# Part of the linear attention moved five phases later, and elementwise work moved to GpSimd, in a fused macaron block

### What does this kernel compute?

```python
x = x + 0.5 * ffn(LN(x))      # in truth: softmax attention, 16 heads of 16, then Wo, L2 norm, Wff, L2 norm, exact gelu
x = x + attn(LN(x))           # linear attention: 8 heads, (q k^T) v without softmax, with biases
x = x + 0.5 * ffn(LN(x))
# ffn: attn = softmax(q k^T / sqrt(D)); z = l2(out @ Wo); z = gelu(l2(z @ Wff))
```

### What does the change do?

The tables of places are new in every entry, with a table FIRST for phases 4 to 8, a table SECOND for phases 9 to 13, and PLAIN left for phases 0, 14 and 15. One lead per kind of step becomes one lead per kind and table. For sequences 3 to 7, xn2, gram, T, VK, G and H are still made in phases 4 to 8; then x1 (1 MB), H and the bias go to DRAM, and in phases 9 to 13 they are loaded again, xn2 is computed a second time (xn3), and xt2, xbias and y are done there. GpSimd multiplies w by its two norm factors ahead of the gelu, which becomes one ScalarE instruction per 8 row tiles (per 4 in the last stage); the residual sum x1 moves from one VectorE instruction to two GpSimd ones. The copy of xn_T goes to VectorE in the tables PLAIN and SECOND.

```diff
+    NOW = 3
+    LATER = B - 2
+    LATE = ("load_x1", "load_h", "xn3", "xt2", "xbias", "y", "save_y")
...
+    def name(p):
+        if p < 0 or p == PHASES:
+            return "START" if p < 0 else "TAIL"
+        if 1 <= p <= B:
+            return "LINEAR" if p <= NOW else "FIRST"
+        return "SECOND" if B < p <= PHASES - NOW else "PLAIN"
...
+                elif kind in LATE and p > B:
+                    put(at + place, kind, p - LATER, i)
...
+                elif kind == "save_x1":
+                    sp.wait_ge(x1_done, chunk(p, CHUNKS - 1))
+                    sp.dma_start(tokens(x1s[p]), xr[:]).then_inc(stored, 16)
+                elif kind == "load_x1":
+                    sp.wait_ge(stored, stored_before((kind, p, i)))
+                    sp.dma_start(xr[:], tokens(x1s[p])).then_inc(xr_loaded, 16)
+                elif kind == "save_h":
+                    sp.wait_ge(H_act, nth("act", "H", p, 0))
+                    sp.wait_ge(bias_dve, p + 1)
+                    sp.dma_start(hs[p], H[:].rearrange("p c d -> p (c d)")).then_inc(h_saved, 16)
+                    sp.dma_start(bs[p], biasw[:]).then_inc(h_saved, 16)
...
+                    for t in range(NT)[c]:
+                        nc.gpsimd.tensor_scalar(wb[:, t, 0:D], wb[:, t, 0:D], ssw[:, t:t + 1], unorm[:, t:t + 1],
+                                                ALU.mult, ALU.mult).then_inc(w_scaled, 1)
+                elif kind == "x1":
+                    rows = slice(i * CT, (i + 1) * CT)
+                    pool.wait_ge(gelu_done, chunk(p, i))
+                    nc.gpsimd.tensor_scalar(wb[:, rows, 0:D], wb[:, rows, 0:D], 0.5, 0.0, ALU.mult, ALU.add
+                                            ).then_inc(x1_half, 1)
+                    pool.wait_ge(xr_loaded, xr_count("load_xr", p))
+                    pool.wait_ge(x1_half, chunk(p, i))
+                    nc.gpsimd.tensor_tensor(xr[:, rows, :], xr[:, rows, :], wb[:, rows, 0:D], ALU.add
+                                            ).then_inc(x1_done, 1)
...
-                    act.wait_ge(norm_step, (p + i + 1) * 5)
-                    for c in range(NT)[norm_cols(p, i)]:
-                        last = nc.scalar.activation(wb[:, c, 0:D], wb[:, c, 0:D], ACT.Gelu,
-                                                    scale=gsc[:, c:c + 1])
-                        if c % CT == CT - 1:
-                            last.then_inc(gelu_done, 1)
+                    c = norm_cols(p, i)
+                    act.wait_ge(w_scaled, p * NT + c.stop)
+                    nc.scalar.activation(wb[:, c, 0:D], wb[:, c, 0:D], ACT.Gelu
+                                         ).then_inc(gelu_done, (c.stop - c.start) // CT)
...
-                elif kind == "x1":
-                    dve.wait_ge(xr_loaded, (p + 1) * 16)
-                    dve.wait_ge(gelu_done, chunk(p, i))
-                    rows = slice(i * CT, (i + 1) * CT)
-                    nc.vector.scalar_tensor_tensor(out=xr[:, rows, :], in0=wb[:, rows, 0:D], scalar=0.5,
-                                                   in1=xr[:, rows, :], op0=ALU.mult, op1=ALU.add
-                                                   ).then_inc(x1_done, 1)
...
+                elif kind == "xt" and (kind, p, i) not in ON_ACT:
+                    if p >= 1:
+                        dve.wait_ge(filled["qk"], nth("pe", "qk", p - 1, 7))
+                        dve.wait_ge(filled["v"], nth("pe", "v", p - 1, 3))
+                    nc.vector.tensor_copy(XT[:, i, :].rearrange("p (b n) -> p b n", b=NB), ps).then_inc(xt_out["dve"], 1)
...
                 elif kind == "y":
-                    pe.wait_ge(H_act, nth("act", "H", p, 0))
+                    if at_once(p):
+                        pe.wait_ge(H_act, nth("act", "H", p, 0))
+                    else:
+                        pe.wait_ge(h_loaded, 32 * kept(p))
```

More of the change, by code:

```diff
@@ L3 @@
 from contextlib import ExitStack
+TABLES = {
+    "START": {
+        "ln_stats": (15.67, 15.74, 15.87, 16.24, 16.75, 16.8, 18.98, 20.19),
+        "ln_aggr": (17.75,),
+        "ln_rstd": (23.46,),
+        "xn": (18.36, 50.42, 50.87, 52.06, 53.06, 54.43, 54.84, 61.39),
+        "xt": (32.37, 44.65),
+        "qk": (63.58, 74.79, 83.73, 85.35),
+        "v": (96.05, 111.34, 128.73),
+        "setup": (78.46,),
+        "weights": (67.85, 100.89, 104.81, 108.14),
+        "stack0": (43.4,),
+        "load_xp": (47.7,),
+    },
+    "PLAIN": {
+        "recip": 4.79,
+        "av": 9.08,
+        "av_next": 1.92,
+        "z": 4.09,
+        "u": (9.42, 12.1, 16.99, 22.37, 30.02, 41.56, 44.7, 56.94),
+        "u_norm": (60.34,),
+        "w_norm": (67.99,),
+        "gelu": (72.03,),
+        "x1": (70.9, 75.88, 76.12, 89.65),
+        "ln_stats": (16.72, 18.07, 26.19, 28.73, 30.22, 30.54, 32.18, 34.76),
+        "ln_aggr": (31.53,),
+        "ln_rstd": (44.19,),
+        "xn": (38.61, 39.51, 40.52, 40.65, 44.94, 46.6, 54.06, 57.98),
+        "xt": (69.1, 72.35),
+        "qk": (76.96, 82.86, 86.07, 90.87, 18.55, 26.9, 32.63, 36.04),
+        "v": (119.55, 125.01, 129.06, 4.46),
+        "load_xp": (27.62,),
+        "stack1": (86.98,),
+        "load_xr": (43.65,),
+        "stack2": (156.4,),
+        "stack3": (158.62,),
+        "stack0": (203.76,),
+        "store": (164.73,),
+    },
+    "LINEAR": {
+        "recip": 3.86,
+        "av": 8.47,
+        "av_next": 1.84,
+        "z": 4.29,
+        "u": (8.58, 9.4, 11.32, 13.84, 17.3, 21.0, 21.95, 23.04),
+        "u_norm": (25.9,),
+        "w_norm": (26.98,),
+        "gelu": (32.08,),
+        "x1": (33.32, 34.06, 34.35, 37.04),
+        "ln2_stats": (36.01, 38.66, 39.01, 39.03, 39.29, 43.85, 44.36, 45.99),
+        "ln2_aggr": (38.84,),
+        "ln2_rstd": (42.97,),
+        "xn2": (39.65, 40.48, 41.16, 41.54, 41.55, 41.99, 44.27, 44.72),
+        "gram": (52.66, 58.38),
+        "xt2": (66.46, 102.13),
+        "T": (63.63,),
+        "VK": (71.26,),
+        "G": (77.15,),
+        "H": (90.18,),
+        "xbias": (105.13, 111.44, 117.73, 118.24),
+        "y": (105.55, 114.51, 117.83, 121.05),
+        "ln_stats": (6.09, 7.82, 8.06, 10.5, 11.44, 14.5, 15.84, 16.99),
+        "ln_aggr": (15.75,),
+        "ln_rstd": (21.98,),
+        "xn": (16.51, 21.0, 24.19, 27.17, 28.44, 32.56, 35.07, 36.73),
+        "xt": (44.35, 46.37),
+        "qk": (78.81, 82.64, 86.81, 97.08, 16.38, 27.98, 36.77, 42.43),
+        "v": (109.98, 126.75, 129.28, 7.87),
+        "load_xp": (88.56,),
+        "stack1": (141.56,),
+        "load_xr": (132.87,),
+        "stack2": (156.96,),
+        "stack3": (158.45,),
+        "stack0": (190.8,),
+        "store": (197.65,),
+    },
+    "FIRST": {
+        "recip": 4.39,
+        "av": 8.13,
+        "av_next": 1.37,
+        "z": 4.6,
+        "u": (8.53, 10.18, 11.43, 14.41, 15.79, 18.19, 22.91, 23.85),
+        "u_norm": (26.46,),
+        "w_norm": (28.41,),
+        "gelu": (32.73,),
+        "x1": (35.3, 35.63, 38.66, 39.07),
+        "ln2_stats": (38.64, 39.41, 40.49, 40.71, 42.29, 47.0, 47.42, 47.49),
+        "ln2_aggr": (40.5,),
+        "ln2_rstd": (44.83,),
+        "xn2": (42.55, 42.81, 43.49, 44.59, 45.03, 45.15, 46.58, 47.44),
+        "gram": (54.31, 58.35),
+        "T": (63.64,),
+        "VK": (67.52,),
+        "G": (72.66,),
+        "H": (85.97,),
+        "ln_stats": (8.19, 8.71, 12.82, 13.23, 13.42, 14.86, 17.02, 17.06),
+        "ln_aggr": (13.16,),
+        "ln_rstd": (22.79,),
+        "xn": (18.96, 27.54, 29.45, 33.44, 34.31, 34.65, 35.03, 35.27),
+        "xt": (44.63, 45.3),
+        "qk": (76.34, 80.25, 92.93, 98.34, 13.21, 18.44, 28.93, 40.66),
+        "v": (111.08, 119.22, 126.97, 3.27),
+        "load_xp": (39.81,),
+        "stack1": (124.5,),
+        "load_xr": (108.94,),
+        "stack2": (132.19,),
+        "stack3": (147.32,),
+        "stack0": (179.25,),
+        "save_x1": (148.09,),
+        "save_h": (171.04,),
+    },
+    "SECOND": {
+        "recip": 3.87,
+        "av": 9.03,
+        "av_next": 2.34,
+        "z": 5.11,
+        "u": (9.22, 10.41, 13.98, 20.89, 28.1, 48.93, 54.69, 60.52),
+        "u_norm": (63.85,),
+        "w_norm": (67.24,),
+        "gelu": (72.53,),
+        "x1": (75.83, 76.14, 76.65, 77.71),
+        "ln_stats": (7.97, 9.48, 9.63, 9.65, 11.4, 13.09, 18.84, 23.62),
+        "ln_aggr": (28.26,),
+        "ln_rstd": (37.8,),
+        "xn": (38.88, 42.09, 42.64, 45.13, 47.08, 47.96, 48.29, 56.84),
+        "xt": (71.17, 72.37),
+        "qk": (76.94, 82.89, 89.54, 94.1, 17.27, 24.61, 33.13, 38.63),
+        "v": (126.35, 131.02, 136.23, 7.9),
+        "load_xp": (47.12,),
+        "stack1": (53.37,),
+        "load_xr": (35.81,),
+        "stack2": (113.58,),
+        "stack3": (114.62,),
+        "stack0": (154.28,),
+        "store": (121.28,),
+        "load_x1": (148.4,),
+        "load_h": (105.29,),
+        "xn3": (89.51, 90.21, 91.17, 93.18, 93.23, 93.81, 94.15, 94.31),
+        "xt2": (106.59, 111.61),
+        "xbias": (112.67, 114.22, 125.46, 125.96),
```

(125 more changed lines are left out.)

96 lines of the change are left out of this document (55 added, 41 removed), and 10 rows, old and new, of the table LEAD.

### What does the profiler show before the change?

The page is one execution under the profiler, slowest core; times in us unless marked ns, Lnnn a source line. Parts: engine busy times, 40 slices in busy tenths (PEclk is TensorE's granted clock), DMA queues, the critical chain, the costliest instruction groups (busy, mean ns, idle before and its releaser), DMA issues.

```text
span 2872.9 us, 87477 instructions
## 1 busy us (share of the span) xinstructions
PE 2670.2 (93%) x35680; PEld 1071.4 (37%) x35680; DVE 2667.4 (93%) x5390; ACT 2713.4 (94%) x5031; POOL 862.2 (30%) x1383
## 2 busy tenths in 40 slices
PE   6899999999999999999999999999989899899987
PEld 2233443434434344343443443333333333233432
DVE  5999998998989989999898999999999999999997
ACT  4999999999999999999999999999999999999998
POOL 2324204343143331432324313132331313233121
PEclk9999999999999999999999999999999999999999
DMA  5331242313422334123341243432324343232440
GB/s 125 55 80 30 50 102 53 81 33 60 105 40 53 74 60 104 32 54 81 60 98 30 51 92 60 92 61 57 79 45 103 60 90 61 51 87 43 89 89 16
DMA packets 151587, 192.90 MB, mean 67 GB/s; under 512 B 34129, under 2 KB 85841, under 8 KB 151186
## 3 DMA queue, kind: packets, MB, share of 16 engines
q1 hardware_dynamic: 150802, 186.52, 31.6%
q0 software_dynamic: 384, 0.79, 0.2%
HBM read 36.18 MB, written 16.78 MB: 18 GB/s over the span
## 4 chain that ended last, share of the span: by engine, by line
PE 35%; ACT 30%; DVE 27%; issue 6%; SPq 1%; DMA 0%; POOL 0%; DVEq 0%; ACTq 0%; POOLq 0%
ACT exp_ring L627 24%; DVE exp_ring L712 23%; PE ring L818 12%; PE ring L872 10%; PE o_acc L883 10%; ACT w_xn L638 2%; PE ring L928 2%; ACT xn_T L646 1%; ACT kq_stage L661 1%; DVE bn_stats L752 1%; ACT ring L633 1%; DVE w_xn L729 1%; ACT L638 1%; ACT L627 1%; DVE v_now L785 1%
## 5 line engine op out<-in xcount | busy, mean ns | idle before, releaser
L712 DVE TENSOR_SCALAR_CACHE_REDUCE exp_ring<-ring 128x1024 f32<-128x1024 f32 x2048 | 2409.7, 1214 | 114.4 <-PE ring L872 105.9
L627 ACT ACTIVATE exp_ring<-exp_ring,neg_max 128x1024 f32<-128x1024 f32 x2048 | 2333.0, 1143 | 84.6 <-DVE exp_ring L712 82.0
L872 PE MATMUL ring<-kq_stack 128*32 128x512 bf16 x16384 | 1176.0, 384 | 120.6 <-DVE exp_ring L712 82.1
L883 PE MATMUL o_acc<-exp_ring,v_scaled 128*32 128x512 f32 x8192 | 1080.1, 600 | 32.3 <-POOL v_scaled L580 22.7
L872 PEld LDWEIGHTS ring<-kq_stack 128*32 128x32 bf16 x16384 | 405.6, 96 | 1035.5 <-DVE exp_ring L712 415.7
L580 POOL TENSOR_TENSOR v_scaled<-v_now,exp_rsums 128x64 f32<-128x64 f32 x512 | 149.9, 293 | 1762.5 <-DVE exp_rsums L722 1745.2
L627 ACT ACTIVATION_READ_ACCUMULATOR exp_ring<-exp_ring,neg_max 128x1 f32 x2048 | 387.8, 189 | 0.0
L883 PEld LDWEIGHTS o_acc<-exp_ring,v_scaled 128*32 128x32 f32 x8192 | 252.5, 111 | 251.3 <-POOL v_scaled L580 40.1
L818 PE MATMUL ring<-ffn_wo_wowff,o_T 128*32 128x256 f32 x4096 | 244.2, 380 | 15.2 <-DVE o_T L719 13.9
L818 PE MATMUL ring<-xn_T,ffn_wqkv 128*32 128x512 f32 x2048 | 249.6, 608 | 8.1 <-DVE exp_ring L712 6.7
L818 PEld LDWEIGHTS ring<-ffn_wo_wowff,o_T 128*32 128x32 f32 x4096 | 132.3, 110 | 126.1 <-DVE exp_ring L712 26.1
(11 more groups left out here) (99 smaller groups left out, 1244.1 us busy)
## 6 DMA issues: line engine op xcount, KB each, us to landing
kq_stack<-kq_parts SPq DMA_DIRECT2D x2028, 64.0 KB, 2.4
x_post<-in_L_attn_x SPq DMA_DIRECT2D x8, 1024.0 KB, 8.8
x_slots<-x_post SPq DMA_DIRECT2D x8, 1024.0 KB, 5.5
x_prep<-x_slots SPq DMA_DIRECT2D x8, 1024.0 KB, 9.2
x_post<-x_slots SPq DMA_DIRECT2D x8, 1024.0 KB, 5.8
x_prep<-in_L_attn_x SPq DMA_DIRECT2D x7, 1024.0 KB, 9.1
out<-x_post SPq DMA_DIRECT2D x7, 1024.0 KB, 5.7
x_prep<-in_L_attn_x SPq DMA_DIRECT2D x2, 512.0 KB, 4.6
```

What stands on the lines that cost most here:

```text
L627: nc.scalar.activation(e, e, ACT.Exp, bias=negmax[:, i % NM:i % NM + 1], scale=-1.0, accum_out=sums[:, g % EG, c:c + 1]).then_inc(exp_done, 1)
L712: nc.vector.tensor_scalar(E[:, (g % EG) * HQ + c, :].rearrange("p (b n) -> p b n", b=NB), ps, -1.0, None, ALU.mult, ALU.min, accum_out=neg ...
L872: last = mm(ps[k:k + COLS, n, :], kq[:, 0, c, j * P + k:j * P + k + COLS], kq[:, 1, c, n * BANK:(n + 1) * BANK], start=True, stop=True)
L883: last = mm(O[32 * c:32 * c + 32, n, :], vsc[a][:, g % EG, c, :], E[:, (g % EG) * HQ + c, n * BANK:(n + 1) * BANK], start=(a == 0 and j == ...
```

### What were the times without the change?

| what | before |
|---|---|
| time, median of 3 runs | 2874.6 us (2874.1 to 2875.76) |
| span of the profiled execution | 2872.9 us |
| TensorE (PE) busy | 2670.2 us, 93% |
| VectorE (DVE) busy | 2667.4 us, 93% |
| ScalarE (ACT) busy | 2713.4 us, 94% |
| GpSimd (POOL) busy | 862.2 us, 30% |
| chain that ended last | PE 35%, ACT 30%, DVE 27%, issue 6% |

### What did the forecast say?

TensorE was taken to bound the phases with linear attention, ScalarE and VectorE the later ones. 2874.6 - 45 (giving phases) + 15 (receiving) - 8 (gelu) + 5 (last stage) gave about 2842 us, range 2814 to 2868.

### What happened to the run time?

About level: a run takes 0.21% less time than it did.

| | before | after |
|---|---|---|
| time, median | 2874.15 us (18 runs, 2872.05 to 2875.76) | 2867.84 us (18 runs, 2865.3 to 2873.28) |
| ratio, 95% interval | | 0.9979 (0.9972 to 0.9986) |
| span of the profiled execution | 2872.9 us | 2864.1 us |

The kernel became 0.21% faster, 6.3 us. 2842 us were forecast: the way was right, the size was a fifth of it.

What follows compares the result with a forecast made beforehand.

Steps and rivals of the forecast that it cites:

- The step that failed: Phases 4 to 8: y matmuls and xn2 transposes leave, 10 us of TensorE each; 9 us off per phase, 45 in sum.
- The price in the phases that took the work: Phases 9 to 13: 10 us more TensorE, VectorE about 165 us, three engines close; 3 us more each, 15 in sum.
- One gelu for eight in the other phases: Phases 0 to 3, 14 and 15: one 2048-column gelu saves ScalarE some 1.9 us per phase; 8 us off together.
- The last stage: End of the kernel: GpSimd's scaling, halving and sum in series before the last store; about 5 us longer.
- The way to the other side: Receiving-phase stalls and delayed v_scaled everywhere eat the 45 us, ending near 2890 us; chance of slower 0.14.
- A chain through one buffer: Receiving phases: GpSimd's x1, store, load of x1 and xn3 through a single buffer stall TensorE 10 us or more each.
- GpSimd delaying v_scaled: Everywhere: GpSimd's long operations delay v_scaled; no separate size or chance given.

### Why was the prediction right in its direction and wrong in its size?

The forecast was 2842 us, 32.6 us below the 2874.6 it started from; the kernel became 6.3 us faster (2874.15 to 2867.84). Phases 4 to 8 give work away (the product y = xn2 @ H and the transposes of xn2, for sequences 3 to 7), and phases 9 to 13 take it.

**The main cause: the work that left came from a stretch where all three engines were nearly full.** Phases 4 to 8 became 21.2 us shorter in sum, 918.3 to 897.1, where 45 were forecast. The kernel before, with that work simply left out and nothing else changed, takes 897.3 us there: even free of any new order, queue or load, the removal gives 21 us. Within the changed kernel's own order it gives 25.3 us (922.4 with nothing deferred), of which the rest of the change takes 4.1 back.

**The step that failed: 10 us of TensorE leave a TensorE-bound phase, so the phase becomes 9 us shorter.** It measured 4.2. I had compared averages over 165 us: TensorE 159.03, ScalarE 156.58, VectorE 153.13. By these ScalarE's idle time, some 8 us, lets 9 us seem possible, but it lies all over the phase. The y matmuls, 7.8 of the 10 us, stand in the last 24 of the 128 exp tiles of a phase, and there, of 32.71 us, TensorE was busy 32.45, ScalarE 30.85 and VectorE 30.68. With seven of eight of these matmuls and transposes gone, and nothing else, TensorE was busy 3.4 us less in the second half of each phase, which became 0.9 us shorter; with ScalarE's and VectorE's share of that work cut to a few columns it became 0.5 us shorter; with all of it left out 3.9 us, and then ScalarE was busy 29.43 of 29.43 us in those tiles. Part of the last step may come from the PSUM ring, six uses of a slot per phase that fall away as well; no run parts the two. The bound could have been worked out ahead, from the exponential's line in the kernel before:

```profile
L627 ACT ACTIVATE exp_ring<-exp_ring,neg_max 128x1024 f32<-128x1024 f32 x2048 | 2333.0, 1143 | 84.6 <-DVE exp_ring L712 82.0
```

24 exp tiles at 1143 ns are 27.4 us of ScalarE, so these 24 tiles could give at most about 5 us.

The Trainium skill says on its page "Perfetto Trace Analysis", in "Identifying the Most-Contended Engine", that the busy share of matmuls is no good measure of how close TensorE is to its peak. The trace agrees: TensorE was 99% busy in that stretch, and 3.4 us less of its busy time made the second half of the phase only 0.9 us shorter. The same section of the Trainium skill would optimize the engine with the highest occupancy first, and judges TensorE's headroom by MFU (the share of its peak arithmetic) and by the busy share of its weight loads. By busy time TensorE came first here and was worth 0.9 us, with the others within 6% of it; its weight loads took 14.42 of 32.71 us.

**The price in the phases that took the work** was put at 3 us each, 15 in sum. Against the kernel before it measured 1.4 each, 6.8 in sum. The changed kernel needs 829.4 us there with nothing deferred and 846.1 with the deferral: the price itself is 3.3 us each, close to the forecast, and it was hidden by the 2 us a phase that the lighter gelu and the new order bring to such phases. I had counted that relief in other places only.

**One gelu for eight in the other phases** was put at 8 us off in sum and measured 1.5 us: phase 0 became 1.3 us shorter, phases 14 and 15 2.2 us, and phases 1 to 3, all of whose linear attention stayed, 2.0 us longer. One gelu took 1913 ns, as good as forecast, but the eight pieces of 495 ns overlap and took 3.3 us together, not 4: ScalarE got 1.4 us per phase, not 1.9. With nothing deferred the seven phases without linear attention lost 13.3 us, but the eight with it grew by 6.8 us in sum. What in the change makes the phases with linear attention longer was not isolated; moving the residual sum x1 back to VectorE doesn't help, since phases 1 to 3 then grew from 553.9 to 560.0 us.

**The last stage** was put at 5 us more and measured 6.9. The mechanism was the one named: scaling, gelu, halving and sum in series. With the residual sum x1 back on VectorE 4.9 us of it return.

**The way to the other side** named two mechanisms. A chain through one buffer that stalls the taking phases by 10 us or more each did not come: they grew by 1.4 us each, and the deferral itself cost them 3.3. GpSimd delaying v_scaled, which TensorE needs for each group of four exp tiles, did come, in a small way. TensorE waited 28.4 us for it in phases 4 to 8, against 14.1 before, and 8.9 us of that stood right behind GpSimd's new scaling of w. With x1 gone from GpSimd it still waited 24.6 us, and those phases became no faster: 899.8 us. With nothing deferred it waited 23.8 us. How much of the time these waits cost, no run shows.

**Balance of it all:** without the deferral the changed kernel took 2874.59 us beside 2873.01 of the kernel before, so that its other parts cancel, and the deferral brings 25.3 us in five phases for 16.7 us in five others. The direction came from that difference, as forecast. Of the 26 us between forecast and result, the giving phases account for 23.8 and the gelu and new order for 6.5; the last stage adds 1.9, and the taking phases, which cost 8.2 us less than forecast, hid some of it.

### To carry to other kernels

Before you price the removal of work, find the tiles between which it stands and take every engine's busy time there; what you gain is bounded by what the next fullest engine still has to do in those tiles, not by the size of the work. Here ScalarE had some 8 us of idle time in 165, but only 1.9 us of it in the 24 tiles that most of the work left. When work moves from one stage to another, price the taking stage by a kernel that has all of the change but the move, and look at the last stage by itself, where an engine of low load may be the slowest one in series.

### What did the runs show besides?

The granted clock of TensorE falls once in most phases. Part of phase 7 of the kernel before, in two stretches (the clock stands behind POOL's numbers):

```profile
1355.17:1362.00 6.83, 4.13 (x52) 1.26 (x48) 6.51 (x14) 6.78 (x12) 6.41 (x10) 1.00 0.00 0
1362.00:1368.83 6.83, 5.50 (x40) 1.27 (x36) 5.32 (x13) 6.45 (x12) 6.45 (x9) 0.50 0.00 0
```

At 1362.0 it drops to 0.50 (1.2 GHz), for 6.83 us, just behind a wait of 2.70 us for v_scaled:

```profile
1361.45 1.49 PE L883 MATMUL o_acc<-exp_ring,v_scaled 128*32 128x512 f32 x8 [2.70 <-POOL v_scaled L580]
```

Phase 6, with about the same wait (2.71 us) and no fall, took 182.4 us instead of 183.8. So some 1.5 us of such a phase goes with the clock. Phases 6 and 8 after the change have no fall either and took 179.0 and 178.5 us: of the 4.2 us that a giving phase gained, 3.4 to 3.9 remain where both sides ran at full clock. The page "TensorE: Matmul & The Clock Gate" of the Trainium skill, under "Terms", puts the penalty at low time times the missing share of the clock, which for 6.83 us at 0.50 would be 3.4 us, an estimate. The trace shows 1.5 us; that TensorE wasn't the only limit would fit that, but no run shows it. In phases 10 to 13 of the kernel before the clock falls too (0.98 to 0.99 in the mean), and all last 167.8 us.
